# Cross-attention of the third layer: where the sums and products of a slot stand between its transposes

## What was changed

Each slot's middle piece stood in two halves, one behind each pair of fills. Now the first pair of fills is followed by the whole middle piece, and the second pair comes after it. For `sums` a call takes four of the twelve key tiles where it took two. The instructions, their number and their waits are the same.

```diff
-                for k in range(lo, lo + 2):
+                for k in range(lo, lo + 4):
                     for r in range(4):
                         m = e.matmul(psum[6][32 * r:32 * r + 32, 0:QUAD], CV[b % 3][0:KP, k, 32 * r:32 * r + 32],
                                      n_p_T[b % 2][0:KP, r, k, :], start=(k == 0), stop=(k == KT - 1))
-                if lo + 2 == KT:
+                if lo + 4 == KT:
                     m.then_inc(s_n_pv, 1)
...
-                for half in range(2):
-                    if 0 <= quad < QUADS:
-                        fill(quad, ts[2 * half])
-                        fill(quad, ts[2 * half + 1])
-                    if made:
-                        product(*made[half])
-                    if b < B:
-                        sums(b, lo + 2 * half)
+                if 0 <= quad < QUADS:
+                    fill(quad, ts[0])
+                    fill(quad, ts[1])
+                for of in made:
+                    product(*of)
+                if b < B:
+                    sums(b, lo)
+                if 0 <= quad < QUADS:
+                    fill(quad, ts[2])
+                    fill(quad, ts[3])
```

## The program it belongs to

```python
ci = rms_norm(hidden_states, ln_post_cross_w)
cq = heads(ci @ cq_w, NH, CHD)
ckv = encoder_outputs @ ckv_w
ck, cv = jnp.split(ckv, 2, axis=-1)
ck, cv = (heads(ck, NH, CHD), heads(cv, NH, CHD))
cctx = sdpa(cq, ck, cv, causal=False)
cctx = cctx.transpose(0, 2, 1, 3).reshape(b, l, CC)
hidden_states = hidden_states + cctx @ cdense_w
```

## Where the time went without the edit

| | |
|---|---|
| median of 3 runs | 2389.21 us (lowest 2384.64) |
| profiled execution | 2383.55 us, span 2381.8 us |
| tensor engine busy (PE) | 2299.6 us, 97% of the span |
| vector engine busy (DVE) | 1576.9 us, 66% |
| scalar engine busy (ACT) | 1289.9 us, 54% |
| mean granted clock of the tensor engine | 0.983 |
| chain that ended last | PE 90%, ACT 5%, DVE 3% |

### One profiled run, no edit

One profiled execution on the slowest core, in us unless ns is written; L12 is line 12 of the kernel. 1 busy time (PEld: TensorE's weight loads), 2 busy tenths in 40 slices (PEclk: granted clock), 3 DMA queues, 4 the chain that ended last, 5 costly groups with the idle time before them and its releaser, 6 DMA issues.

```text
span 2381.8 us, 42122 instructions
## 1 busy us (share of the span) xinstructions
PE 2299.6 (97%) x16416; PEld 1900.5 (80%) x16416; DVE 1576.9 (66%) x4256; ACT 1289.9 (54%) x2204; POOL 669.4 (28%) x752
## 2 busy tenths in 40 slices
PE   6979999999999999789999999999999999999999
PEld 3857999999999895456666666556899999999988
DVE  2256777777777656677777777414777777777764
ACT  1235555555555543267777777412555555555553
POOL 0045343444443224210000000011543434344330
PEclk8889999999999999899999999899999999999999
DMA  8720111111211110010000000310021111111010
GB/s 264 201 93 17 46 43 46 43 48 41 58 31 43 55 36 21 1 53 27 27 27 27 27 14 1 127 36 4 19 58 40 50 45 44 46 43 46 27 54 17
DMA packets 36136, 116.02 MB, mean 49 GB/s; under 512 B 4618, under 2 KB 18546, under 8 KB 35938
## 3 DMA queue, kind: packets, MB, share of 16 engines
q1 hardware_dynamic: 33474, 101.04, 14.0%
q10 hardware_dynamic: 2464, 12.29, 2.0%
HBM read 112.40 MB, written 0.92 MB: 48 GB/s over the span
## 4 chain that ended last, share of the span: by engine, by line
PE 90%; ACT 5%; DVE 3%; DMA 1%; issue 0%; ACTq 0%; SPq 0%; DVEq 0%
PE bank L1051 20%; PE bank L1038 19%; PE bank L1065 12%; PE bank L1799 7%; PE bank L582 7%; PE bank L2062 3%; PE bank L1812 3%; PE bank L1785 3%; ACT n_scores L1911 3%; PE bank L678 2%; PE bank L1759 2%; PE bank L2075 2%; PE bank L875 1%; PE bank L1763 1%; PE bank L1232 1%; PE bank L1077 1%
## 5 line engine op out<-in xcount | busy, mean ns | idle before, releaser
L1101 ACT CAST p_T_high<-bank 125x512 fp32r<-125x512 f32 x672 | 350.6, 595 | 515.9 <-PE bank L1065 515.9
L1158 DVE TENSOR_TENSOR p_T_low<-bank,p_T_high 125x512 fp32r<-125x512 f32 x672 | 422.5, 684 | 258.0 <-ACT p_T_high L1101 258.0
L1124 DVE CUSTOM_DVE_ANT_0 scores<-bank,mask 128x500 f32<-128x500 f32 x672 | 418.4, 672 | 0.8 <-PE bank L1038 0.8
L1111 ACT ACTIVATE scores<-scores,row_max 128x1500 f32<-128x1500 f32 x224 | 353.4, 1578 | 2.7 <-DVE row_max L1129 2.7
L1051 PE MATMUL bank<-p_T_high,keys_nat_high 125*128 125x256 f32 (+1 forms) x1152 | 346.0, 300 | 1.7 <-ACT inverse L1108 1.7
L1051 PE MATMUL bank<-p_T_high,keys_nat_low 125*128 125x256 f32 (+1 forms) x1152 | 346.3, 301 | 0.0
L1051 PE MATMUL bank<-p_T_low,keys_nat_high 125*128 125x256 f32 (+1 forms) x1152 | 346.2, 301 | 0.0
L1065 PE MATMUL bank<-ident,scores 128*125 128x128 f32 x2688 | 331.1, 273 | 2.7 <-ACT scores L1111 2.7
L1065 PEld LDWEIGHTS bank<-ident,scores 128*125 128x125 f32 x2688 | 318.2, 187 | 5.7 <-ACT scores L1111 5.7
L1038 PE MATMUL bank<-keys_T_high,q_stage_high 128*128 128x500 f32 x672 | 280.1, 417 | 0.0
L1946 DVE CUSTOM_DVE_ANT_0 n_scores<-bank,n_zeros 112x500 f32<-112x500 f32 x384 | 236.9, 673 | 56.7 <-PE bank L1785 56.7
(11 more groups left out here) (242 smaller groups left out, 3611.9 us busy)
## 6 DMA issues: line engine op xcount, KB each, us to landing
ctx_T<-in_ctxT SPq DMA_DIRECT2D x32, 750.0 KB, 4.3
ctx_nat<-in_ctx SPq DMA_DIRECT2D x32, 672.0 KB
q_and_o<-in_ctxT SPq DMA_DIRECT2D x16, 750.0 KB, 9.2
n_ctx_T<-in_ctxT SPq DMA_DIRECT2D x16, 750.0 KB, 4.2
q_and_o<-in_ctx ACTq DMA_DIRECT2D x16, 672.0 KB
mask_bytes<-in_mask SPq DMA_DIRECT2D x32, 187.5 KB, 5.2
weights<-in_L_W SPq DMA_DIRECT2D x4, 1024.0 KB, 6.2
ctx_nat<-in_ctx SPq DMA_DIRECT2D x32, 78.0 KB
```

What stands on the lines that cost most here:

```text
L1101: e.copy(PTs[0][g % 2][0:KP, 4 * c:4 * c + 4, lo:lo + 128], psum[3 + c][0:KP, :].rearrange("p (k r) -> p k r", k=4)).then_inc(s_eh, 1)
L1111: e.activation(SB[s % 2], SB[s % 2], ACT.Exp, bias=mx[:, s % 4, 3:4], accum_out=mx[:, s % 4, 4:5]).then_inc(s_ex, 1)
L1124: e.tensor_tensor_reduce(out=SB[u % 2][:, c * CHK:(c + 1) * CHK], in0=psum[c][:, 0:CHK], in1=mb[:, c * CHK:(c + 1) * CHK], scale=1.0, scal ...
L1158: e.tensor_tensor(low, psum[3 + c][0:KP, :].rearrange("p (k r) -> p k r", k=4), high.bitcast(F32), ALU.subtract).then_inc(s_el, 1)
```

## A guess before measuring

The prediction took the tensor engine to bound the kernel, busy 381.85 of 390.00 us. Of at most 18 us of new waits about half is absorbed, so 8 us on a level of about 2386 gives 2394 us, between 2382 and 2407.

## Timing with the edit

The kernel now needs 0.64% more time.

The changed kernel took 2400.2 us in the median (2399.56 to 2400.31) against 2387.19 us of the kernel before, run beside it: a ratio of 1.0064, 95% interval 1.0046 to 1.0082. One of the four runs of the kernel before took 4637.36 us; it counts in that median, but not in the ratio, and the other three took 2384.64, 2385.18 and 2389.21 us. By the ratio the change is slower by some 15 us, well outside the noise.

The account below looks back on a forecast made before the run.

Parts of the forecast that it names:

- the tensor engine sets the pace: Third layer's cross-attention: tensor engine busy 381.85 of 390.00 us, with only 4.6 + 3.5 us waiting for scalar-engine copies.
- the gain would be small: Tensor engine's waits for scalar-engine copies of transposes: an earlier copy wins at most 8.1 us, and little of it expected.
- a fourth bank with 0.35 us to spare: Product slots, vector engine: the fourth bank's copy, moved 0.94 us, leaves about 0.6 us of wait, 18 us at most.
- half of it would be absorbed by the waits already there: Key slots of 15 batch elements: about half of at most 18 us vanishes in existing waits, so 8 us are added.
- the scalar engine's loop from second pair to second pair: Scalar engine's copies, exponentials, copies: length unchanged as both ends move together, so little of the 8.1 us is won.

## Afterwards

### Why the prediction was right, and where its sizes were off

The main cause of the slower time is the order of two pieces of work on the vector engine. Joined products move a slot's second pair of transposes back. The vector engine empties the slot's fourth transposed bank only behind the low part of the keys, and that low part waits for the scalar engine's high part, which stands behind the third bank's copy. So the fourth bank is empty too late and the next slot's transposes wait, twice in a batch element. With the change left as it is and that one copy put ahead of the low part, the kernel took 2381.9 us, not 2400.2, and the two slots that follow key products went from 5.19 and 5.35 us to 4.52 and 4.55. The same order in the kernel before changed nothing (2385.3 us against 2385.25).

The Trainium skill, in "Perfetto Trace Analysis", under "Tensor Engine Instruction (MATMUL, LD_WEIGHTS)", says that the scalar and vector engines run their work strictly first in, first out. This case's trace agrees: the vector engine stood idle for 1.20 us, about 0.6 of them beside a full bank, because the low part was ahead of that copy.

Point by point:

- That the tensor engine sets the pace and that the gain would be small was right. It was busy 381.85 of 390 us before and 370.06 after, and the slots that gained won 0.38 us in a batch element.
- That a fourth bank with 0.35 us to spare, moved by 0.94 us, leaves a wait of about 0.6 us in two slots of each batch element was right: the trace has waits of 0.42 and 0.57 us in a batch element, 28 in all and 14.1 us over the stage, where 18 us had been given as the most.
- That half of it would be absorbed by the waits already there, so that 8 us stay, is the term that was mis-sized. The two slots grew by 0.49 and 0.70 us, at least their whole waits; the kernel lost some 15 us. In 390 us of the stage the waits for the scalar engine that were to take up the delay shrank by 5.0 us at the transposes, but 3.6 us of new ones came up before the sums, whose values the scalar engine copies behind the third bank. What did come off was 0.38 us for a batch element in the three slots with sums, 4.9 us in 13 of them, and that stood nowhere in the sum.
- That the scalar engine's loop from second pair to second pair keeps its length, since both ends move together, was right inside the steady run and wrong at its end. With both kinds of piece joined, the slots at which sums and products meet changed by 0.04 and 0.10 us. With the sums alone joined, one of these grew by 0.90 us and the other shrank by 0.82; with the products alone joined, one grew by 0.89 and the other shrank by 0.34. And behind the last joined sums come slots without a middle piece, where only one end moves: the wait for the scalar engine there rose from 0.84 to 1.74 us, the tensor engine's clock fell, and slots 91 to 94 took 20.22 us, not 16.76. These 3.5 us were missing from the sum. They are read from the changed kernel's trace; that the last joined sums bring the wait and, in the executions traced, the fall was shown with the fourth copy moved ahead, where putting these sums alone back in halves brought the wait back to 0.84 us and the kernel from 2381.9 to 2375.0 us. That these 3.5 us and the 4.9 us of gain, both left out of the sum, nearly cancel is luck.

### What to carry to other kernels

When a piece of work on the pacing engine is moved, follow its output through the queues of the engines that empty it: what stands ahead of that copy, and what does that wait for? A copy that frees a bank belongs ahead of work that has to wait for a third engine. And where a steady pattern ends, a shift that was free inside it may lengthen a wait, since only one end of the loop moves there.

### What the runs showed of the hardware

The fall of the clock was not expected. It lies in the stage's last slots, 91 to 94; the first three of these have nothing between their two pairs of transposes. In the kernel before, a wait of 0.84 us and two of about 0.3 us in slots 91 to 93 left the granted clock at 1.00. In the kernel with the change and the fourth copy first, the first of these waits was 1.74 us, and the mean granted clock was 0.63 and 0.52 in the stretch of 10 us with the wait and in the next one, the second near the lower of the two levels (1.2 GHz, the other being 2.4). The wait grew by 0.90 us and the four slots by 6.4 us (16.76 to 23.15). The Trainium skill, in "TensorE: Matmul & The Clock Gate", under "What's actually happening", names these two levels. The trace agrees: the 16 transposes of a slot took 3.82 us at the lower one, and twice 1.06 us at the upper. In two of the ten runs of the kernel with the change and the fourth copy first, at 2375.71 and 2376.63 us and a mean granted clock of 0.981, the fall seems not to have come; no trace shows these two.

Joining pieces is itself worth a little. In the kernel before and the changed one, sixteen products of the sums (weights times values) took 0.89 us from their start to that of the next work, and 32 in one piece 1.65 us, 0.13 us less than two pieces of 16. What makes the difference was not tested.
